# Projections of batches 1 to 7 from fp16 parts: three 16-bit products in place of one fp32 product

**Profile.** How to read it: one execution, slowest core, us unless ns; L and a number is a source line. 1 busy time by engine, 2 the same in 40 slices (tenths; PEclk the granted TensorE clock), 3 DMA queues, 4 the chain that set the end, 5 groups by cost and what they waited for, 6 DMA issues and landing times.

```text
span 1886.2 us, 45836 instructions
## 1 busy us (share of the span) xinstructions
PE 1797.6 (95%) x19137; PEld 953.8 (51%) x19137; DVE 1402.3 (74%) x4347; ACT 837.4 (44%) x984; POOL 358.4 (19%) x358
## 2 busy tenths in 40 slices
PE   6799999999999999999999999999999999999898
PEld 3344655445554545545455455454555445554454
DVE  6876698857988489865897759986698856988234
ACT  1556322763247522564315742277322763237521
POOL 5213020222112220112201212022120231112100
PEclk8699999999999999999999999999999999999999
DMA  8421440224302433205232063121540214401000
GB/s 234 99 60 34 126 101 13 70 51 118 92 24 59 102 90 79 62 11 139 56 76 70 3 157 76 38 70 24 136 101 13 70 40 119 101 13 48 2 1 23
DMA packets 63150, 132.06 MB, mean 70 GB/s; under 512 B 10912, under 2 KB 30112, under 8 KB 56992
## 3 DMA queue, kind: packets, MB, share of 16 engines
q1 hardware_dynamic: 62944, 129.13, 27.2%
HBM read 69.60 MB, written 57.15 MB: 67 GB/s over the span
## 4 chain that ended last, share of the span: by engine, by line
PE 71%; DVE 11%; issue 6%; ACT 5%; DMA 3%; POOL 2%; SPq 1%; POOLq 0%; DVEq 0%; ACTq 0%
PE psum L550 21%; PE psum L520 18%; PE psum L622 9%; PE psum L509 6%; PE psum L536 6%; ACT region L805 4%; PE psum L474 4%; DVE mx L1117 3%; PE psum L451 3%; PE psum L440 3%; DMA k_st<-scratch 2%; PE psum L721 2%; DVE mx L1113 2%; DVE dump L1121 1%; POOL rstd L900 1%
## 5 line engine op out<-in xcount | busy, mean ns | idle before, releaser
L805 ACT ACTIVATE region<-psum 128x1024 f32<-128x1024 f32 x576 | 557.2, 1026 | 268.8 <-PE psum L550 268.3
L1117 DVE TENSOR_REDUCE mx<-psum 128x1 f32<-128x512 f32 (+2 forms) x1120 | 574.4, 525 | 97.1 <-PE psum L550 90.0
L520 PE MATMUL psum<-region,w 128*128 128x512 f16 x2048 | 519.8, 378 | 0.0
L550 PE MATMUL psum<-k_st,q_st 96*32 96x512 bf16 (+7 forms) x3768 | 456.3, 333 | 34.8 <-DVE mx L1113 7.9
L798 ACT ACTIVATE region<-psum 128x512 f16<-128x512 f32 x256 | 152.9, 597 | 556.8 <-PE psum L520 444.7
L550 PE MATMUL psum<-q_st,k_st 99*32 99x512 bf16 (+4 forms) x5976 | 326.8, 328 | 22.6 <-ACT region L805 11.0
L622 PE MATMUL psum<-region,v_all 128*32 128x256 f32 (+3 forms) x4096 | 321.6, 409 | 4.3 <-issue 2.2
L909 POOL TENSOR_SCALAR_AFFINE_SELECT region<-region 128x512 f32<-128x512 f32 x256 | 170.2, 684 | 742.9 <-ACT region L805 741.9
L520 PEld LDWEIGHTS psum<-region,w 128*128 128x128 f16 x2048 | 195.1, 97 | 213.4
L550 PEld LDWEIGHTS psum<-k_st,q_st 96*32 96x32 bf16 (+1 forms) x3768 | 151.9, 96 | 268.3 <-DVE mx L1121 57.1
L1121 DVE CUSTOM_DVE_ANT_0 dump<-psum,tri_sb 128x128 bf16<-128x128 f32 x896 | 235.6, 281 | 0.0
(11 more groups left out here) (94 smaller groups left out, 1254.3 us busy)
## 6 DMA issues: line engine op xcount, KB each, us to landing
scratch<-parts SPq DMA_DIRECT2D x62, 384.0 KB, 4.4
q_st<-scratch SPq DMA_DIRECT2D x31, 768.0 KB, 7.2
k_st<-scratch SPq DMA_DIRECT2D x31, 768.0 KB, 8.4
scratch<-parts SPq DMA_DIRECT2D x62, 256.0 KB, 4.5
region<-in_xt SPq DMA_DIRECT2D x8, 1024.0 KB, 11.6
x_res<-in_x SPq DMA_DIRECT2D x8, 1024.0 KB, 9.7
out<-y SPq DMA_DIRECT2D x16, 512.0 KB, 2.9
scratch<-parts SPq DMA_DIRECT2D x62, 128.0 KB, 4.3
```

What stands on the lines that cost most here:

```text
L520: mm = pe.matmul(psum[:, q, :], w1[:, c, o * P:(o + 1) * P], a[:, c, :], start=(c == 0 and i == 0), stop=(c == 7 and i == 1), skip_group_c ...
L550: mm = pe.matmul(psum[i:i + columns[0], bank, col:col + n], weights[..., at + i:at + i + columns[0]], moving, start=start, stop=stop, skip ...
L805: act.activation(probs[:, U % RING, 2 * h:2 * h + 2, :], psum[:, 2 * h:2 * h + 2, :], ACT.Exp, scale=SCALE).then_inc(exp_done, 1)
L1117: op = dve.tensor_reduce(mx[:, g % 2, j, t, a // BANK:a // BANK + 1], psum[:, bank, col:col + wide], AX.X, ALU.max)
```

**Timings so far.**

| what | value |
|---|---|
| time, median of 3 runs | 1884.86 us (1884.03 to 1886.75) |
| the profiled execution's own time | 1887.88 us |
| its span | 1886.2 us |
| TensorE busy | 1797.6 us (95%) |
| VectorE busy | 1402.3 us (74%) |
| ScalarE busy | 837.4 us (44%) |
| GpSimd busy | 358.4 us (19%) |
| TensorE's share of the chain of waits that ended last | 71% |
| VectorE's share of that chain | 11% |
| mean granted clock of TensorE | 0.981 |
| q and k projections (L474), TensorE busy, all batches | 121.6 us |
| exponential of 1,024 columns on ScalarE (L805), mean of one | 1026 ns |

**Reference program.**

```python
q, k, v = x @ wq, x @ wk, x @ wv            # 256 -> 256 each, 16 heads of 16
q, k = rope(q), rope(k)
scores = q @ k.T / sqrt(16)                  # per head, causal
o = softmax(scores) @ v
x = layernorm(x + o @ wo)
h = concat([x, -x])                          # MLP with weights +1 or -1 and scales s0, s1, s2
h = 2 * relu(s0 * (h @ sign(k0)))
h = 2 * relu(s1 * (h @ sign(k1)))
out = layernorm(x + s2 * (h @ sign(k2)))
```

**Modification.** For the batches after the first, x and the three weights are each scaled by a power of two found from their largest absolute value, and are split into a rounded fp16 part and an fp16 rest (`x_h`, `x_l`, `w_h`, `w_l`). Each fp32 product of the projections becomes three: high by high, high by low and low by high. The largest value is found on VectorE over each partition, spread as a diagonal, and brought to all partitions with one product of ones on TensorE, at one more step (`SCALES`) in the order of the maxima. ScalarE rounds x at the start of the third group's units; VectorE takes the rests at two places. In the first batch the weights are split at the same places. The results are scaled back in the copy of v and in the multiply and the add of the rotation. The first batch's own projections stay fp32.

```diff
+SCALES = (G - 1, None, 0)
 ...
+        if g == G - 1 and n == 8:
+            MX_ORDER.append(SCALES)
+SCALES_AT = MX_ORDER.index(SCALES)
+TOP_AT = SCALES_AT - 5
+LESS_AT = (SCALES_AT + 13, SCALES_AT + 16)
+ROUND_X = (2, 0)
...
+            XW = ((x_h, w_h), (x_h, w_l), (x_l, w_h))
+            WX = ((x_h, w_h), (x_l, w_h), (x_h, w_l))
...  project_v
-                        mm = pe.matmul(psum[:, t // 2 - (0 if first(b) else 2 * h), (t % 2) * D:(t % 2 + 1) * D],
-                                       x_t[:, c, t * P:(t + 1) * P], w_qkv[:, c, 0, :],
-                                       start=(c == 0), stop=(c == NC - 1), skip_group_check=True)
+                        for i, (xs, ws) in enumerate(((x_t, w_qkv),) if first(b) else XW):
+                            mm = pe.matmul(psum[:, bank, (t % 2) * D:(t % 2 + 1) * D],
+                                           xs[:, c, t * P:(t + 1) * P], ws[:, c, 0, :], ...)
...  project_qk
-                    mm = pe.matmul(psum[:, bank + h, :],
-                                   w_qkv[:, c, 1 + n % 2, (n // 2) * P:(n // 2 + 1) * P],
-                                   x_t[:, c, h * BANK:(h + 1) * BANK], ...)
+                    for i, (xs, ws) in enumerate(((x_t, w_qkv),) if first(b) else WX):
+                        mm = pe.matmul(psum[:, bank + h, :],
+                                       ws[:, c, 1 + n % 2, (n // 2) * P:(n // 2 + 1) * P],
+                                       xs[:, c, h * BANK:(h + 1) * BANK], ...)
...  maxima, TensorE
+                    if (g, j, u) == SCALES:
+                        pe.wait_ge(diag_done, min(b + 1, B - 1))
+                        n0 = 0 if first(b) else 3
+                        pe.matmul(psum[:, mx_bank(b, e), n0 * P:4 * P], ones[:, :],
+                                  diags[:, n0:4, :].rearrange("p n d -> p (n d)"), ...).then_inc(mx_mm, 1)
+                        yield
+                        continue
...  ScalarE
+            def round_x(b):
+                act.wait_ge(up_done, b)
+                act.wait_ge(qk_mm, b * 4)
+                act.activation(x_h[:, :, :], x_t, ACT.Copy, scale=up[:, 3:4]).then_inc(xh_done, 1)
+                if b == 1:
+                    for n in range(3):
+                        act.activation(w_h[:, :, n, :], w_qkv[:, :, n, :], ACT.Copy, scale=up[:, n:n + 1])\
+                            .then_inc(wh_done, 1)
...  rotation, VectorE, batches after the first
-                dve.tensor_tensor(turned, ps, cos_sb[:, :], ALU.mult).then_inc(cos_done, 1)
+                    dve.scalar_tensor_tensor(out=turned, in0=ps, scalar=down[:, 1 + n % 2:2 + n % 2], in1=cos_sb[:, :],
+                                             op0=ALU.mult, op1=ALU.mult).then_inc(cos_done, 1)
...
-                dve.tensor_tensor(turned, turned, rest, ALU.add).then_inc(turned_done, 1)
+                    dve.scalar_tensor_tensor(out=turned, in0=rest, scalar=down[:, 1 + n % 2:2 + n % 2], in1=turned,
+                                             op0=ALU.mult, op1=ALU.add).then_inc(turned_done, 1)
...  VectorE, new
+            def find_tops(b):
+                if b == 1:
+                    dve.tensor_reduce(w_tops[:, :, :], w_qkv, AX.X, ALU.max, apply_absolute_value=True)\
+                        .then_inc(w_top_done, 1)
+                    dve.wait_ge(w_top_done, 1)
+                    dve.tensor_tensor(tops[:, 0:3], w_tops[:, 0, :], w_tops[:, 1, :], ALU.max).then_inc(top_done, 1)
+                dve.wait_ge(xt_loaded, b * 16 + 16)
+                dve.sem_inc(dve_passed, 1)
+                dve.tensor_reduce(tops[:, 3:4], x_t.rearrange("p c n -> p (c n)"), AX.X, ALU.max,
+                                  apply_absolute_value=True).then_inc(top_done, 1)
+                dve.wait_ge(top_done, b + 1)
+                if b == 1:
+                    dve.tensor_tensor(diags[:, :, :], ...)
+                else:
+                    dve.tensor_scalar(diags[:, 3, :], id_sb[:, :], tops[:, 3:4], None, ALU.mult)\
+                        .then_inc(diag_done, 1)
+            def find_scales(b, e):
+                n0 = 0 if b == 1 else 3
+                dve.wait_ge(mx_mm, (b - 1) * MXB + e + 1)
+                dve.tensor_reduce(top_max[:, n0:4], psum[:, mx_bank(b - 1, e), n0 * P:4 * P]
+                                  .rearrange("p (n d) -> p n d", d=P), AX.X, ALU.max).then_inc(mx_read, 1)
+                if b == B:
+                    return
+                ...      # four tensor_scalar of at most 4 columns: bound, power, up, down, each after the one before
+            def less_x(b, c):
+                dve.wait_ge(xh_done, b)
+                dve.wait_ge(up_done, b)
+                dve.scalar_tensor_tensor(out=x_l[:, c, :], in0=x_t[:, c, :], scalar=up[:, 3:4], in1=x_h[:, c, :],
+                                         op0=ALU.mult, op1=ALU.subtract).then_inc(xl_done, 1)
+                if b == 1 and c == NC - 1:
+                    for n in range(3):
+                        ...      # the same for w_l[:, :, n, :], 512 columns
...  maxima, VectorE
+                    if e == TOP_AT and b < B - 1:
+                        find_tops(b + 1)
+                    if e in LESS_AT and b < B - 1:
+                        less_x(b + 1, LESS_AT.index(e))
+                    if (g, j, u) == SCALES:
+                        find_scales(b + 1, e)
+                        yield
+                        continue
```

More of the change, by code:

```diff
@@ L24 @@
 import numpy as np
-F32, BF16, F16, U8 = mybir.dt.float32, mybir.dt.bfloat16, mybir.dt.float16, mybir.dt.uint8
+F32, BF16, F16, U8, U32 = (mybir.dt.float32, mybir.dt.bfloat16, mybir.dt.float16, mybir.dt.uint8,
+                           mybir.dt.uint32)
 ALU, ACT, AX = mybir.AluOpType, mybir.ActivationFunctionType, mybir.AxisListType
@@ L50 @@
 W1_SCALE = 1.0 / 16
+TOP = 14
+EXPONENT = 0x7f800000
 OUT_FACTOR = 2.0 * 2.0 * 2.0 / W1_SCALE
@@ L160, in build @@
         psum = ctx.enter_context(nc.psum_tensor("psum", [P, 8, BANK], F32))
-        w_qkv = sb("w_qkv", [P, NC, 3, D], F32)
+        w_h = sb("w_h", [P, NC, 3, D], F16)
+        w_l = sb("w_l", [P, NC, 3, D], F16)
         w_o = sb("w_o", [P, NC, D], F32)
@@ L185, in build @@
         x1 = sb("x1", [P, T, D], F32)
+        w_qkv = x1[:, 0:NC * 3, :].rearrange("p (c n) d -> p c n d", c=NC)
+        x_h = sb("x_h", [P, NC, S], F16)
+        x_l = sb("x_l", [P, NC, S], F16)
+        ones = sb("ones", [P, P], F32)
+        w_tops = sb("w_tops", [P, NC, 3], F32)
+        tops, top_max, bound, power, up = (sb("tops", [P, 4], F32), sb("top_max", [P, 4], F32),
+                                           sb("bound", [P, 4], F32), sb("power", [P, 4], F32), sb("up", [P, 4], F32))
+        down = sb("down", [P, 3], F32)
         v_all = sb("v_all", [P, T, H * V_ROW + 32 - V_ROW], F32)
@@ L194, in build @@
         swapped, turned, rest = rope_buf[:, 0, :], rope_buf[:, 1, :], rope_buf[:, 2, :]
+        diags = swapped[:, 0:4 * P].rearrange("p (n d) -> p n d", d=P)
         region = sb("region", [P, 8192], F32)
@@ L249, in build @@
         mx_mm, mx_read = sem("mx_mm"), sem("mx_read")
+        w_top_done, top_done, diag_done = sem("w_top_done"), sem("top_done"), sem("diag_done")
+        bound_done, power_done, up_done, down_done = (
+            sem("bound_done"), sem("power_done"), sem("up_done"), sem("down_done"))
+        xh_done, xl_done, wh_done, wl_done = sem("xh_done"), sem("xl_done"), sem("wh_done"), sem("wl_done")
         m_found = sem("m_found")
@@ L386, in load_xt @@
             def load_xt(nxt, f):
-                sp.wait_ge(qk_mm, nxt * 4)
+                if nxt == 1:
+                    sp.wait_ge(qk_mm, 4)
+                else:
+                    sp.wait_ge(xl_done, (nxt - 1) * NC)
                 sp.sem_inc(sp_passed, 1)
@@ L449, in project_v @@
                 for t in range(4 * h, 4 * h + 4):
+                    bank = t // 2 - (0 if first(b) else 2 * h)
                     for c in range(NC):
-                        mm = pe.matmul(psum[:, t // 2 - (0 if first(b) else 2 * h), (t % 2) * D:(t % 2 + 1) * D],
-                                       x_t[:, c, t * P:(t + 1) * P], w_qkv[:, c, 0, :],
-                                       start=(c == 0), stop=(c == NC - 1), skip_group_check=True)
+                        for i, (xs, ws) in enumerate(((x_t, w_qkv),) if first(b) else XW):
+                            mm = pe.matmul(psum[:, bank, (t % 2) * D:(t % 2 + 1) * D],
+                                           xs[:, c, t * P:(t + 1) * P], ws[:, c, 0, :],
+                                           start=(c == 0 and i == 0),
+                                           stop=(c == NC - 1 and (first(b) or i == len(XW) - 1)),
+                                           skip_group_check=True)
                 mm.then_inc(v_mm, 1)
@@ L459, in project_qk @@
                 if h == 0:
[L460 to L463, removed]
+                    if n == 0 and first(b):
+                        pe.wait_ge(xt_loaded, 16)
```

(77 more changed lines are left out.)

**Estimate beforehand.** TensorE bounds the projections; TensorE and VectorE, both nearly full, bound the last group's maxima. The terms gave 1885 - 25 + 30 = 1890 us, lowered to 1887 because some stalls fall together; range 1870 to 1902.

**After the run.** The kernel now needs 1.8% more time.

The changed kernel takes 1917.95 us (1915.75 to 1923.35, 4 runs) against 1884.44 us (1881.59 to 1886.75, 4 runs) of the kernel before: a ratio of 1.0183, 95% interval 1.0157 to 1.0209. It is slower by 33.5 us.

What follows compares the result with a forecast made beforehand.

Steps and rivals of the forecast that it cites:

- VectorE's added work: Where the last group's maxima are found: largest x 2.4 us, rests 2.4, small operations about 1.1, together 5.9 us a batch.
- once-only work on the weights: First batch: twice 1536 columns on VectorE and as many on ScalarE, costing about 3 us.
- ScalarE's rounding: Its 2 us of rounding hold up exponentials, costing another 0.4 us a batch.
- The cost of three 16-bit products: A 3.60 us fp32 projection becomes twelve fp16 products, about 2.6 us plus a 0.16 tail: some 0.85 saved.
- The gain on the path: Cheaper projections and v on TensorE save 3.6 us in each of seven batches, 25 us.
- the last two projections: They fill the wait for the layernorm; shorter ones wait for its rows, so 0.6 of 1.7 us counts.
- How much of it TensorE stands for: TensorE, able to run two maxima steps ahead, stands 1.5 us at largest value, 0.6 at scales, 1.3 at rests: 3.4.
- The way to a faster kernel: VectorE's idle time there and in later units absorbs most added work: 1.8 us stall a batch, 1875 us; faster chance 0.36.

**Why the prediction was wrong.**

The main cause of the slowdown is VectorE's added work on x, about 6 us in each of seven batches, placed between maxima that TensorE waits for. TensorE pauses for it, and in most batches its granted clock falls at the longest of the pauses. With the once-only work on the weights already out, leaving out VectorE's work on x (with its product of ones on TensorE, and ScalarE's wait of 4.7 us for the first scale) took the time from 1904.1 to 1868.2 us, 35.9 us. Between two kernels without ScalarE's rounding the same step was 38.1 us, 1901.3 to 1863.25. The second cause is the once-only work on the weights in the first batch: leaving it out took the time from 1917.95 to 1904.1 us, 13.9 us by the medians and 12 by the ratios. Against both stands the gain of the products, 21.7 us when all preparation was left out. ScalarE's rounding makes up the rest, about 3 to 5 us. In the order in which they were taken away the steps are 13.9 + 35.9 + 5.0 - 21.7 = 33.1 us, against 33.5 measured. As they lead from the changed kernel back to the one before, they have to add up so; what is shown is each step, not the sum.

**The cost of three 16-bit products: right.** The prediction took 2.6 + 0.16 us for a q or k projection that took 3.60. In the changed kernel's trace, twelve products of 512 columns start 0.216 us apart, so the fp32 product took the time of four of them and the new one takes three. The Trainium skill says, in "FP8 and Floating Point Precision", TensorE Precision Notes, that true FP32 is four passes through the array (high and low parts, each with each), and the trace agrees.

**The gain on the path, forecast at 25 us: right.** The products alone gave 21.7 us, with an interval of 17 to 28, and 29.0 over the seven periods of its trace. Between the exponentials of the last group and those of the next batch's first group, a batch gains 1.0 to 1.1 us within the group and 1.9 behind it in nearly every batch. The prediction counted only 0.6 of the 1.7 us that the last two projections save, as TensorE would wait for the layernorm behind them. That wait came: in each of the seven batches TensorE now stands 1.5 us for the normalised rows (0.94 and 0.55), where it stood for none before.

**VectorE's added work, forecast at 5.9 us a batch: right.** The rows of the changed kernel's trace add up to 2.27 us for the largest value of x, 0.29 for the diagonal, 0.29 for reading the product, 0.69 for the four small steps, and 2.56 for the rests, 6.1 us. The Trainium skill, "VectorE: DVE Perf Modes", the perf-mode tier table, lists `tensor_reduce` at 1x alone for every kind of operand; the same table has 2293 ns for a `tensor_tensor` of 2,048 fp32 elements at 1x. This trace has 2.27 us for the reduction of 2,048 fp32 columns, 1.1 ns a column, which agrees.

**How much of it TensorE stands for: wrong, and the main step that failed.** The prediction said that TensorE can run two steps of maxima ahead, and would stand for 3.4 of the 5.9 us a batch (1.5 at the search for the largest value, 0.6 at the scales, 1.3 at the rests), 24 us in all. Measured are 5.1 a batch, 35.9 in all by the medians, 40 by the two ratios with an interval of about 30 to 49, and 40.8 by the periods of the traces. Two things make the difference.

The pauses are a little longer than forecast. Where the clock stayed, a batch lost 2.5 us at the search and the scales, where 2.1 were forecast, and 1.5 at the rests, where 1.3 were: 4.0 in place of 3.4. So about a third of VectorE's added 6.1 us vanished in its idle time. Little more was to be had there: VectorE was at 9.2, 7.9 and 8.2 of 10 in the three windows of that stretch before the change, and its gaps were its own waits for TensorE's next product, 0.2 to 0.8 us each, and one of 1.45.

The larger part is the clock, for which the prediction's sum had no term. The changed kernel and three of its variants (weights left out; weights and rounding left out; rests moved) keep the search at the same place. Their traces have 24 batches between the first and the last, and in all of them TensorE pauses for 2.16 us at the search. What such a batch then loses at the search and the scales goes with its clock alone:

| at 1.2 GHz there | batches | lost, us |
|---|---|---|
| not at all | 6 | 2.5 |
| 3.4 us | 14 | 4.1 (4.0 to 4.2) |
| 6.8 us | 4 | 5.6 (5.5 to 5.7) |

So 3.4 us at 1.2 GHz cost 1.6 us. Over the six batches of the kernel with the weights left out the clock took 9.6 us. With VectorE's work on x gone as well, no such stretch is left in them. Why the same pause brings the clock down in one batch and not in another stays open.

The two placements tried bear this out. The search was moved into a unit in which VectorE waits 2 us for TensorE, and the rests behind the last maxima: a batch then lost 0.3 us at the search and the scales in place of 2.5 or more, with no lower clock there, and the time was 1904.7 us with the same work. Moving the rests alone brought nothing that can be measured (1917.0 us), for TensorE then waited 1.7 us for them ahead of the next projection.

**The once-only work on the weights, forecast at 3 us: wrong, by a factor of four.** The prediction priced it as VectorE and ScalarE time of 1536 columns each and let most of it be absorbed. It measured 12 to 14 us. Four effects stood on top of one another in the first batch. The two searches and a diagonal four times as wide follow each other on VectorE without a step of maxima between them (4.9 us), and TensorE stands for 4.48 us. The scale of x is then ready so late that ScalarE sits for 9.42 us in front of the rounding, with exponentials behind it in its order. ScalarE then rounds for 3.9 us, and TensorE stands for another 2.88. The rests of the weights make it stand for 3.70 more. The pauses also cost clock: at or behind them the granted clock was 0.72, 0.83 and 0.69 of 2.4 GHz in windows of 10 us where the kernel before had 1.00, and the stretches at 1.2 GHz in the first batch grew from 6.8 to 20.5 us. With the weights left out they were 6.8 again. How the 14 us divide between pauses and clock was not measured apart; at the 1.6 us that 3.4 us at 1.2 GHz cost in later batches, the 13.7 us more would make about 6 us, an estimate. The Trainium skill, "TensorE: Matmul & The Clock Gate", What's actually happening, describes an array that runs at 1.2 GHz after idling and at 2.4 GHz after it has been kept busy; this trace agrees, with 0.93 in the window in which the pause of 4.48 us begins and 0.72 in the next.

**ScalarE's rounding, forecast at 0.4 us a batch or 2.8 in all: about right.** Leaving it out brought 2.8 us with VectorE's work in place; it cost 5.0 without that work. Neither is clear of the noise.

**The sum.** Forecast were 25 us of gain against 30 of cost, and then 3 us were taken off because stalls might fall together. The gain came out 3 us smaller, and the cost was about 55 us. From 1887 to 1918 us, 12 us are missing at VectorE's work on x, 11 at the weights, 3 at the gain, 2 at the rounding, and 3 are those taken off. The way to a faster kernel that the prediction named, that VectorE's idle time takes up most of the added work, did not come about: it took up a third.

**What to carry to other kernels.**

Where two engines hand each other PSUM banks in turn and both are nearly full (here 9.6 and 9.2 of 10), read the small gaps of the slower one as mostly part of the cycle. Here 4.0 of 6.1 us of inserted work were paid, and the clock came on top. Give the clock a term of its own: a pause of 2.16 us went with a lower clock in 18 of 24 batches, at 1.6 us or more each. Look then for a place where the engine truly waits for something long (here 2 us for a transpose), and see what the moved work's own input has to overtake on the way. Price one-off work apart from the per-batch work: the first batch has its own schedule.

A change that trades TensorE passes for preparation elsewhere should be sized before any question of overlap, here as 3 to 4 us gained against 6.1 us added on VectorE in a batch: it pays only if about half of the added work really vanishes.

**What the runs showed of the hardware.**

- Rounding with a scale from a per-partition column cost ScalarE 2.01 us for 2,048 fp32 columns from SBUF, no more per column than the exponential of 1,024 columns from PSUM (1.03 us).
- A `scalar_tensor_tensor` in place of a `tensor_tensor` in the rotation costs VectorE little: 1.27 and 1.28 us for 1,024 columns against 1.21 and 1.22 before.
- With the 1 MB load of x issued ahead of the two 768 KB loads that TensorE needs next, TensorE waited 1.4 to 3.1 us in each of six batches for the second of them. In the changed kernel it was at most 1.2 us. On average 1.8 us a batch were lost there, with a lower clock in three of the six, and that is about half of the 3.5 us that hiding the search brought back.
- A pause of TensorE of 2.16 us went with 3.4 us or more at 1.2 GHz in 18 of 24 batches, and with none in 6.
